# A selective-scan kernel: its spread DMAs, squares, comparisons and sums over states rearranged

## The chip, the core and the metric

One core of a Trainium2 chip runs the whole program. It has five instruction streams: TensorE (PE, matrix products into the accumulation memory PSUM), VectorE (DVE), ScalarE (ACT), GpSimd (POOL) and SyncE (SP, which only issues DMAs here). Each runs its instructions in the order written; semaphores order the engines against each other. The metric is the time of one execution on the device in microseconds (us); a lower time is better.

## What is computed

Two layers on 32 images of 96 channels and 48 x 48 pixels. The change touches only layer 0's scan part:

```python
x_conv = silu(dwconv(x_in @ in_proj_w.T + in_proj_b))      # b, 96, 48, 48
sim = cosine similarity of each pixel to the centre pixel  # b, 2304
sort_idx = argsort(-sim); inv_idx = argsort(sort_idx)
xseq = x_conv's pixels in the order sort_idx; xs = [xseq, flip(xseq)]
dts, Bs, Cs = split(xs @ x_proj_w); dts = softplus(dts @ dt_projs_w + bias)
def step(h, t):                                            # 16 states per channel
    h = exp(dt * A) * h + (dt * x) * B
    return h, sum over states of h * C
y = scan forwards + flip(scan backwards) + D * xs; y = y in the order inv_idx
yl = layernorm(y over channels); lc = silu(batchnorm(dwconv(x_conv)))
out = ((yl + lc) * softmax gate) @ out_proj_w.T
```

A quantised feed-forward layer follows, then a deformable convolution and a second feed-forward layer; these are pass two of the program.

## The kernel before

Pass one (`pass_one`) treats four images at once in a pipeline. While image i is scanned, image i+1 is ordered by similarity, image i+2 is normalised and convolved, and image i-1 is put back into pixel order and normalised. A lap of 72 steps does one image for each of these roles; each engine's code is one loop over the steps, in which the order of the calls is the order of the engine's queue. At which step a piece of work stands is written out by hand in constants (`E_NORM`, `O_CMP`, `NORM`, `CONV`, `DT_AT`, `BC_AT` and so on).

The scan has two directions, each cut into three thirds of 768 pixels: six rounds. A round has 12 steps, 4 groups of states by 3 groups of 32 channels. One step holds 4 states x 32 channels in 128 partitions and 768 pixels in columns. A step's work is: PE copies B's rows to the partitions (`replicate`, line 752, two products); DVE multiplies by dt*x (`drives`, 1149) and runs the recurrence (`recurrence`, 1165); ACT makes the decay (`decays`, 986) and keeps the last column (994); POOL multiplies the states by C (line 1368, tile hc); PE sums over the states (`add_state`, 763: one step, 96 output rows; or `add_states`, 775: three steps, 32 output rows each, in three row groups of the result). `add` takes the first form in rounds below `TOGETHER_FROM`, the second from there on, three steps after the weighting (`LAG`). DVE takes a round's sum (1176, 1180) in the third step of the next round. The buffers bind the engines: a decay has 3 buffers, a state h 4 (`HR`), a weighted state 5 (`HC`), and PE writes the copied rows of step s into the bank that step s-2's recurrence freed.

Before a round, its step sizes are prepared at the step in `DT_AT`: PE (701), ACT (925 to 936), DVE (1128), ACT (940), POOL (1292, 1297: dt in tile rel; 1302: dt*x in tile one_e). SP then spreads them over the partitions (`spread`, 618): for each of 3 channel groups 4 DMAs of 32 rows, first for dt (dtr), then for dt*x (dxr). C's rows reach the partitions by 4 DMAs for each group of three steps (`spread_c`, 638). The B/C products stand at `BC_AT` (708, 950, 951, 1139, 955, 956, 1306, 960).

Ordering an image: PE turns its rows (steps 0 to 5), DVE compares every pixel's similarity with 128 others at a time in 18 comparisons of 2304 down to 128 columns (1241, from `O_CMP`), POOL makes the masks for equal values (1331, 1334: `ties`), PE counts (867, 870), DVE takes the rank (1228), POOL scatters rows by indirect DMA (1316). Putting back the previous image: POOL gathers 18 tiles, two a step, from step 7 on (1354); at `E_NORM` ACT squares all 18 (1070) into the comparisons' memory, DVE reduces them (1258), ACT and DVE make the factor (1073 to 1075, 1261, 1263), ACT scales (1079), PE turns (741). The comparisons wait for that reduce. Normalising (797, 801, 1009 to 1019, 1196 to 1201) runs three steps a chunk from `NORM`; the convolution's nine taps (812) three a step from `CONV`, three steps a chunk. Pass two (`pass_two`) is a separate block with memory of its own.

## Time and profile before

| What | us |
|---|---|
| Median of 3 runs | 18248.87 (18233.88 to 18252.44) |
| The profiled execution | 18395.5 |
| Its span, first to last instruction | 18392.4 |
| Busy in the span: DVE, PE, POOL, ACT | 14108.2, 13268.3, 12335.6, 8908.6 |
| Granted clock of PE, mean | 0.826 of 2.4 GHz |

Times in the profile are us unless marked ns, from the span's start. Busy is the time in which an engine has an instruction at work; matmuls overlap, and their ends are modelled, so a busy PE is not one at its peak. "x <- y" after an idle time names the engine, tile and line whose end released the wait; "issue" is idle time for which the profile shows no releaser. An fp32 product counts as two records. The granted clock is PE's, as a share of its upper level.

### The profile page before, as it was taken

What the parts mean: (1) busy time and instruction counts of PE and PEld (TensorE: products, weight loads), DVE (VectorE), ACT (ScalarE), POOL (GpSimd) and SP (SyncE); (2) the same over time, 40 slices, a digit from 0 to 9 for tenths busy, and PEclk for the clock granted to TensorE, in tenths of its full rate; (3) what the DMA queues carried; (4) which work ended last, traced back from release to release, by engine and by line L of the source; (5) the groups of instructions that cost most, each with busy time, mean ns of one, the idle gap of its engine ahead of it and who ended that gap; (6) DMA issues with size and microseconds to landing.
All of it is one profiled execution on the core that took longest, in us unless ns stands there. A gap on an engine that the chain in (4) does not pass through costs nothing. (4 is left out here: it accounts for less than half of the span.)

```text
span 18392.4 us, 187064 instructions
## 1 busy us (share of the span) xinstructions
PE 13268.3 (72%) x52714; PEld 6518.8 (35%) x53295; DVE 14108.2 (77%) x18932; ACT 8908.6 (48%) x16476; POOL 12335.6 (67%) x10756
## 2 busy tenths in 40 slices
PE   6777777777777777777776366666666666666665
PEld 3333333333334333433332133333333333333332
DVE  4788888888878888888877277777777777777777
ACT  4556565655555555555554244444444444444442
POOL 3777777777777777777777266666666666666665
PEclk8899999999999999999988577777777777777776
DMA  2333333333333333333333355555555555555554
GB/s 53 96 99 99 98 99 97 101 96 100 96 95 101 97 101 97 101 97 100 98 95 94 88 159 160 158 157 157 154 159 159 158 160 160 161 158 155 158 159 130
DMA packets 1297950, 2235.15 MB, mean 122 GB/s; under 512 B 713341, under 2 KB 759125, under 8 KB 1284629
## 3 DMA queue, kind: packets, MB, share of 16 engines
q1 hardware_dynamic: 896022, 1090.20, 22.8%
q0 software_dynamic: 368640, 1076.24, 20.6%
q10 hardware_dynamic: 32256, 56.64, 1.0%
q8 instruction: 441, 7.23, 0.2%
q14 instruction: 591, 4.84, 0.1%
HBM read 1493.27 MB, written 275.76 MB: 96 GB/s over the span
## 5 line engine op out<-in xcount | busy, mean ns | idle before, releaser
L1608 POOL DMA_INDIRECT G<-corners,idx x5184 | 4929.0, 951 | 3260.6 <-issue 1407.9
L1368 POOL TENSOR_TENSOR hc<-h,crep 128x768 f32<-128x768 f32 x2304 | 4177.3, 1815 | 2245.5 <-DVE h L1165 1086.8
L1149 DVE TENSOR_TENSOR ps<-dxr,ps 128x768 f32<-128x768 f32 x2304 | 2192.2, 951 | 1274.4 <-PE ps L752 1103.9
L1165 DVE TENSOR_TENSOR_SCAN h<-decay,carry,ps 128x768 f32<-128x768 f32 x1536 | 2777.0, 1808 | 90.6 <-ACT decay L986 37.5
L763 PE MATMUL ps<-hc,sel 128*96 128x512 f32 (+1 forms) x6144 | 2431.7, 521 | 474.9 <-POOL hc L1368 362.7
L986 ACT ACTIVATE decay<-dtr,a_neg 128x768 f32<-128x768 f32 x2304 | 2121.5, 927 | 522.3 <-DVE h L1165 504.4
L1897 DVE TENSOR_TENSOR G<-G,ps 128x1152 f32<-128x1152 f32 (+1 forms) x1152 | 1724.8, 1497 | 0.0
L1639 PE MATMUL ps<-cols_t,w_def 128*96 128x384 f32 x3456 | 1443.5, 583 | 316.2 <-ACT prow L1827 298.9
L752 PE MATMUL ps<-bq,pick 128*128 128x256 bf16 (+1 forms) x4027 | 1083.8, 342 | 795.3 <-DVE h L1165 496.2
L763 PEld LDWEIGHTS ps<-hc,sel 128*96 128x96 f32 x6144 | 972.7, 174 | 1678.5 <-issue 1058.8
L883 PE MATMUL ps<-xcp,w_local 128*96 128x384 f32 x3456 | 1459.0, 544 | 130.3 <-ACT local_c L1054 130.3
L1910 DVE TENSOR_TENSOR ps<-ps,G 128x384 f32<-128x384 f32 (+1 forms) x2304 | 1408.2, 611 | 47.5 <-DVE ps L1910 0.4
L1165 DVE TENSOR_TENSOR_SCAN h<-decay,ps 128x768 f32<-128x768 f32 x768 | 1343.9, 1750 | 66.5 <-ACT decay L986 25.9
L1782 ACT ACTIVATE sq<-ps 96x384 f32<-96x384 f32 x576 | 280.0, 486 | 2167.4 <-issue 1085.2
L812 PE MATMUL ps<-xnp,w_conv 128*96 128x384 f32 x3456 | 1250.0, 499 | 16.3 <-DVE xnp L1201 13.4
L1776 ACT ACTIVATE cols_t<-ps 128x512 f32<-128x512 f32 (+1 forms) x1728 | 834.1, 484 | 809.6 <-PE ps L1626 398.2
L1626 PE MATMUL ps<-ident,G 128*128 128x128 f32 x5184 | 1055.3, 323 | 101.8 <-DVE G L1912 40.2
L1639 PEld LDWEIGHTS ps<-cols_t,w_def 128*96 128x96 f32 x3456 | 664.2, 198 | 1030.2 <-issue 670.4
L1626 PEld LDWEIGHTS ps<-ident,G 128*128 128x128 f32 x5184 | 819.9, 171 | 520.2 <-issue 407.3
L994 ACT ACTIVATE carry<-h 128x1 f32<-128x1 f32 x1536 | 302.3, 197 | 1374.1 <-DVE h L1165 1359.6
L752 PEld LDWEIGHTS ps<-bq,pick 128*128 128x128 bf16 x4608 | 403.1, 102 | 1557.5 <-issue 601.5
L1741 PE MATMUL ps<-sel_off,offc 96*128 96x27 f32 x1152 | 280.5, 393 | 868.0 <-ACT offc L1837 861.9
(235 smaller groups left out, 24443.8 us busy)
## 6 DMA issues: line engine op xcount, KB each, us to landing
crep<-c_rows SPq DMA_DIRECT2D x3072, 96.0 KB
dtr<-rel SPq DMA_DIRECT2D x2304, 96.0 KB
dxr<-one_e SPq DMA_DIRECT2D x2304, 96.0 KB
corners<-prow SPq DMA_DIRECT2D x1536, 72.0 KB
G<-corners,idx POOLq DMA_INDIRECT x5184
x_in<-in_x SPq DMA_DIRECT2D x32, 864.0 KB
local_all<-local_c ACTq DMA_DIRECT2D x192, 144.0 KB
sim<-sorted_rows SPq DMA_DIRECT2D x32, 864.0 KB, 6.8
```

Source lines behind the costliest of these rows:

```text
L752: m = pe.matmul(wide(bank_of("step", s), P)[:, a:b], Wt["pick"][:, ng, :], M["tall"]["bq"][:, q % 2, a:b], start=True, stop=True)
L763: m = pe.matmul(wide(BY, C)[:, a:b], Wt["sel"][:, cg, :], hc[:, v % HC, a:b], start=(v % ROUND == 0), stop=(v % ROUND == ROUND - 1))
L883: m = pe.matmul(ps[0:C, BV, 0:CH], Wt["w_local"][:, t, :], M["tall"]["xcp"][:, 8 * c + t // 3:8 * c + t // 3 + 8, t % 3:t % 3 + W], start= ...
L986: act.activation(decay[:, s % 3, :], dtr[:, q % 2, cg, :], ACT.Exp, scale=Wt["a_neg"][:, direction(q)[0], ng, cg:cg + 1]).then_inc(S["s_de ...
L1149: dve.tensor_tensor(drive, dxr[:, q % 2, cg, :], drive, ALU.mult).then_inc(S["s_drive"], 1)
L1165: dve.tensor_tensor_scan(along(h[:, v % HR, :], k), along(decay[:, v % 3, :], k), along(wide(bank_of("step", v % STEPS), P), k), first, AL ...
L1368: pool.tensor_tensor(hc[:, v % HC, :], h[:, v % HR, :], crep[:, g % CRING, :], ALU.mult).then_inc(S["s_weighted"], 1)
L1608: pool.indirect_dma_start(M["G"][:, slot(g), k, :], None, table(r), bass.IndirectOffsetOnAxis(M["idx"][side(r)][:, t, k:k + 1], 0)).then_i ...
L1626: m = pe.transpose(ps[:, BT + n % 2, (k % 4) * P:(k % 4 + 1) * P], M["G"][:, slot(t - 1), k, 0:P], ident[:])
L1639: m = pe.matmul(ps[0:C, BN, 0:CH], Wt["w_def"][:, k, :], M["cols"][:, of_e(w)[1] % 2, k, :], start=(k == 0), stop=(k == TAPS - 1))
L1897: dve.tensor_tensor(rows[:, :, 1:], rows[:, :, 1:], by[:, :, 1:].unsqueeze(3).to_broadcast([P, n, CORNERS - 1, C]), ALU.mult).then_inc(S[" ...
L1910: dve.tensor_tensor(acc[:, 0:n], acc[:, 0:n], rows[:, :, q], ALU.add).then_inc(S["p_half"], 1)
```

## The change

- A step's 128 rows are ordered by channel, then state, where they were by state, then channel. The selection tables pick and sel, and the load of a_log, follow. With that order one DMA spreads a channel group: `spread` issues 3 in place of 12, `spread_c` 1 in place of 4.
- The sums over states are made in three row groups at once in all six rounds; the weighted state has 6 buffers.
- The gathered rows are squared in thirds, at steps 13, 16 and 19, by ACT with its accumulator into var_y; the reduce on DVE is gone. Each third of the gathers has a semaphore. The factor is made at steps 20 and 21, the scaling stands at 22 to 24.
- The comparisons write 8-bit numbers, start at step 17 and no longer wait for the squares; ties have 6 buffers and start at step 16; ranks and scatters come two steps sooner.
- Normalising starts at step 38, the convolution at 44, in four parts a chunk (3, 2, 2, 2 taps). The first B/C product moves from step 3 to 4.

```diff
-    state = np.repeat(np.arange(N).reshape(NG, NG), GS, axis=1)
+    state = np.tile(np.arange(N).reshape(NG, NG), (1, GS))
...
-HC = 5
-TOGETHER_FROM = 4
+HC = 6
+TOGETHER_FROM = 0
...
-E_NORM = 17
+E_SQUARE = (13, 16, 19)
+E_NORM = 20
...
-O_CMP = 19
+O_CMP = 17
+O_TIE = O_CMP - 1
+TIES = 6
...
-NORM = 40
+NORM = 38
 CONV = NORM + 6
+CONV_TAPS = (0, 3, 5, 7, TAPS)
...
-BC_AT = (3, 16, 27, 38, 51, 63)
+BC_AT = (4, 16, 27, 38, 51, 63)
...
                 for g in range(CG):
-                    for j in range(NG):
-                        sp.dma_start(rep[j * GS:(j + 1) * GS, q % 2, g, :],
-                                     src[g * GS:(g + 1) * GS, :]).then_inc(S[f"{done}{g}"], 16)
+                    sp.dma_start(rep[:, q % 2, g, :], src[g * GS:(g + 1) * GS, :].unsqueeze(1).to_broadcast([GS, NG, SC])
+                                 ).then_inc(S[f"{done}{g}"], 16)
...
-                for j in range(NG):
-                    n = NG * (g % NG) + j
-                    sp.dma_start(crep[j * GS:(j + 1) * GS, g % CRING, :],
-                                 dram["c"][q % 2, n:n + 1, :].partition_broadcast(GS)).then_inc(S[f"s_crep{g % CRING}"], 16)
+                n = NG * (g % NG)
+                sp.dma_start(crep[:, g % CRING, :], dram["c"][q % 2, n:n + NG, :].unsqueeze(0).to_broadcast([GS, NG, SC])
+                             ).then_inc(S[f"s_crep{g % CRING}"], 16)
...
+                if s in E_SQUARE:
+                    i = E_SQUARE.index(s)
+                    act.wait_ge(S[f"e_gather{i}"], (lap[0] + 1) * each_gather)
+                    if past("e_sq") + i:
+                        act.wait_ge(S["e_sq"], past("e_sq") + i)
+                    for t in range(TPS * i, TPS * (i + 1)):
+                        m = act.activation(M["e_squares"][:, t % TPS, :], ended[:, t, :], ACT.Square,
+                                           accum_out=M["var_y"][:, t:t + 1])
+                    m.then_inc(S["e_sq"], 1)
...
-                    act.activation(e_squares, ended[:], ACT.Square).then_inc(S["e_sq"], 1)
...
                     dve.tensor_scalar(M["cmp"][:, t % 2, t * P:L], sim[:, t * P:L], dist[:, t:t + 1],
                                       float(t * P - L), ALU.is_ge, ALU.add,
-                                      accum_out=M["not_after"][:, t:t + 1]).then_inc(S["o_cmp"], 1)
+                                      accum_out=M["not_after"][:, t:t + 1], saturate=False).then_inc(S["o_cmp"], 1)
...
-                    dve.wait_ge(S["e_sq"], past("e_sq") + 1)
-                    dve.tensor_reduce(var_y[:], e_squares, AX.X, ALU.add).then_inc(S["e_var"], 1)
-                if n == 3:
                     dve.wait_ge(S["e_root"], past("e_root") + 1)
...
-                    if t >= 2:
-                        pool.wait_ge(S["o_ranked"], past("o_ranked") + t - 1)
+                    if t >= TIES:
+                        pool.wait_ge(S["o_ranked"], past("o_ranked") + t - TIES + 1)
```

## Rows read from the trace of the kernel before

**Rows 1.** Windows of the whole span: length, busy us (instructions) by engine, clock, DMA.
```profile
2443.10:9223.10 6780.00, 5313.26 (x23162) 2617.43 (x23568) 5527.28 (x5237) 3876.84 (x6360) 5096.47 (x3829) 0.92 0.38 98
10340.00:18392.40 8052.40, 5439.38 (x18967) 2680.17 (x18966) 6014.93 (x11212) 3228.35 (x7168) 4929.01 (x5184) 0.72 0.55 155
```

**Rows 2.** The same view, six stretches of one image: steps 0, 9, 18, 36, 48, 64 on.
```profile
3364.94:3400.78 35.84, 35.63 (x188) 22.51 (x191) 27.56 (x27) 21.27 (x43) 20.47 (x12) 0.98 0.27 80
3400.78:3444.33 43.55, 30.09 (x104) 14.18 (x104) 29.16 (x24) 22.81 (x38) 39.20 (x31) 0.93 0.51 127
3444.33:3532.57 88.24, 68.93 (x352) 33.78 (x357) 79.15 (x83) 36.81 (x64) 63.73 (x61) 0.86 0.36 94
3532.57:3584.21 51.64, 34.90 (x111) 15.59 (x113) 40.84 (x45) 30.93 (x54) 45.59 (x33) 0.97 0.36 99
3584.21:3646.77 62.56, 55.08 (x224) 25.91 (x226) 52.92 (x53) 51.45 (x76) 41.66 (x28) 1.00 0.38 98
3646.77:3672.94 26.17, 18.35 (x87) 8.27 (x88) 21.79 (x17) 13.22 (x18) 21.10 (x14) 0.74 0.38 91
```

**Rows 3.** DVE's waits, 2443.1 to 9223.1: who, whom, us in total, times, longest.
```profile
DVE ps L1149 <- PE ps L752: 734.3, 683, 7.4
DVE var_y L1258 <- ACT cmp L1070: 139.5, 22, 6.4
DVE mag L1128 <- ACT one_e L936: 100.4, 21, 6.1
DVE ps L1149 <- DMA dxr<-one_e: 81.2, 23, 4.2
```

**Rows 4.** Groups by line (busy us, mean ns | idle before): steps 0 to 8; steps 48 to 63.
```profile
L763 PE MATMUL ps<-hc,sel 128*96 128x512 f32 (+1 forms) x28 | 10.2, 486 | 0.0
...
L812 PE MATMUL ps<-xnp,w_conv 128*96 128x384 f32 x92 | 32.5, 488 | 0.4 <-DVE xnp L1201 0.4
```

**Rows 5.** Timeline of PE in step 57: start us, us, engine, line, operation, tiles.
```profile
3623.75 1.49 PE L775 MATMUL ps<-hc,sel 128*32 128x512 f32 x12
3625.17 2.18 PE L812 MATMUL ps<-xnp,w_conv 128*96 128x384 f32 x6
```

**Rows 6.** Timeline of SP's DMA issues in steps 8 to 12.
```profile
3399.10 7.72 SPq L618 DMA_DIRECT2D dtr<-rel  x12
3406.87 7.58 SPq L618 DMA_DIRECT2D dxr<-one_e  x12
3414.74 0.34 SPq L674 DMA_DIRECT2D x_in<-in_x  x1
```

**Rows 7.** DMA issues: count, KB each, median us from issue to landing.
```profile
scan_rows<-unit SPq DMA_DIRECT2D x96, 288.0 KB, 2.8
```

**Rows 8.** Timeline of POOL, ACT and DVE around step 17; brackets: idle before, and whose end.
```profile
3430.84 1.81 POOL L1368 TENSOR_TENSOR hc<-h,crep 128x768 f32<-128x768 f32 x1
3435.06 1.81 POOL L1368 TENSOR_TENSOR hc<-h,crep 128x768 f32<-128x768 f32 x1
3438.31 0.94 POOL L1354 DMA_INDIRECT unit<-scan_rows,rank  x1 [0.30 <-issue]
...
3440.78 1.64 ACT L1070 ACTIVATE cmp<-unit 128x1728 f32<-128x1728 f32 x1 [6.29 <-DMA unit<-scan_rows,rank]
...
3442.46 1.95 DVE L1258 TENSOR_REDUCE var_y<-cmp 128x18 f32<-128x1728 f32 x1 [6.30 <-ACT cmp L1070]
3447.37 2.60 DVE L1241 TENSOR_SCALAR_CACHE_REDUCE cmp<-sim,dist 128x2304 bf16<-128x2304 f32 x1
```

**Rows 9.** Groups by line, ACT, 2443.1 to 9223.1.
```profile
L1079 ACT ACTIVATE unit<-unit,root_y 128x96 f32<-128x96 f32 x396 | 111.7, 360 | 0.6
```

**Rows 10.** Instructions of line 1925 in pass two: duration ns min/median/max.
```profile
L1925 DVE TENSOR_TENSOR xq<-ps,rs x384: 543/554/555, 10302.9 to 18380.0; 96x384 fp8e5<-96x384 f32 x192
```

**Rows 11.** PE's waits, 2443.1 to 9223.1.
```profile
PE ps L867 <- POOL tie L1334: 363.7, 193, 3.7
PE ps L763 <- POOL hc L1368: 264.4, 177, 2.4
```

More of the change, by code:

```diff
@@ L299, in _ @@
                         dve.memset(M["xpad"][:, 1:PH - 1, 0:PW:PW - 1], 0.0)
-                        dve.memset(M["one"][:], 1.0)
+                        dve.memset(M["one"][:], 1.0).then_inc(F["f_one"], 1)
+                        dve.wait_ge(F["f_one"], 1)
+                        dve.tensor_copy(M["one8"][:], M["one"][:], saturate=False)
                 nc.all_engine_barrier()
@@ L476, in pass_one_memory @@
         tall=tall, x=low("x_in", [L]), xn=b("xnp", [P, PH, PW]), xpad=low("xcp", [PH, PW]), sim=b("sim", [P, L]),
-        rows=b("rows", [P, NT, C]), unit=b("unit", [P, NT, C]), cmp=b("cmp", [P, 2, L], BF16),
-        tie=b("tie", [P, 2, P], BF16), same=b("same", [P, P]), one=b("one", [P, 1], BF16), work=low("work", [3, CH]), local=b("local_c", [C, 2, CH]),
+        rows=b("rows", [P, NT, C]), unit=b("unit", [P, NT, C]), cmp=b("cmp", [P, 2, L], FP8),
+        tie=b("tie", [P, TIES, P], BF16), same=b("same", [P, P]), one=b("one", [P, 1], BF16),
+        one8=b("one8", [P, 1], FP8), e_squares=b("e_squares", [P, NT // NSC, C], BF16), work=low("work", [3, CH]), local=b("local_c", [C, 2, CH]),
         zpart=b("zpart", [C, NCH]), rlen=b("rlen", [P, NT]), root_x=b("root_x", [P, NT]), dist=b("dist", [P, NT]),
@@ L513, in pass_one, with gathered @@
     dtr, dxr, crep, decay, h, hc = (M[n] for n in ("dtr", "dxr", "crep", "decay", "h", "hc"))
+    each_gather = 16 * NT // NSC
+    def gathered(eng, laps_done):
+        for i in range(NSC):
+            eng.wait_ge(S[f"e_gather{i}"], laps_done * each_gather)
     chunk = lambda c: slice(c * CH, (c + 1) * CH)
@@ L650, in store_rows @@
                 if E and i == 1:
-                    sp.wait_ge(S["e_gather"], past("e_gather") + 16 * NT)
+                    gathered(sp, lap[0] + 1)
                 tiles = slice(TPS * c, TPS * (c + 1))
@@ L688, in _ @@
                 for g in range(CG):
-                    sp.wait_ge(S[f"s_dtr{g}"], laps * 16 * NG * R)
-                    sp.wait_ge(S[f"s_dxr{g}"], laps * 16 * NG * R)
+                    sp.wait_ge(S[f"s_dtr{g}"], laps * 16 * R)
+                    sp.wait_ge(S[f"s_dxr{g}"], laps * 16 * R)
         @block.tensor
@@ L801, in normalise @@
                     pe.matmul(ps[0:C, BS, 0:CH], Wt["mean"][:], M["tall"]["work"][:, 2, :], start=True, stop=True).then_inc(S["n_var"], 1)
-                c, part = sub_chunk(s, CONV, 3)
+                c, part = sub_chunk(s, CONV, CPARTS)
                 if c is not None:
@@ L810, in normalise @@
                             pe.wait_ge(S["o_local"], past("o_local") + NCH)
-                    for t in range(3 * part, 3 * part + 3):
+                    for t in range(CONV_TAPS[part], CONV_TAPS[part + 1]):
                         m = pe.matmul(ps[0:C, BV, 0:CH], Wt["w_conv"][:, t, :],
@@ L814, in normalise @@
                                       start=(t == 0), stop=(t == TAPS - 1))
-                    if part == 2:
+                    if part == CPARTS - 1:
                         m.then_inc(S["n_conv"], 1)
@@ L1019, in normalise @@
                     act.activation(newton, inv, ACT.Square).then_inc(S["n_inv"], 1)
-                c, part = sub_chunk(s, CONV, 3)
-                if c is not None and part == 2:
+                c, part = sub_chunk(s, CONV, CPARTS)
+                if c is not None and part == CPARTS - 1:
                     act.wait_ge(S["n_conv"], past("n_conv") + c + 1)
@@ L1224, in order @@
                     if j == 0 and E:
-                        dve.wait_ge(S["e_gather"], past("e_gather") + 16 * NT)
+                        gathered(dve, lap[0] + 1)
                     if j == 0 and lap[0]:
@@ L1235, in order @@
                         dve.wait_ge(S["o_sim"], past("o_sim") + NCH)
-                        if E:
-                            dve.wait_ge(S["e_var"], past("e_var") + 1)
                     if t >= 2:
@@ L1333, in ties @@
                     pool.wait_ge(S["o_same"], past("o_same") + t + 1)
-                    pool.tensor_tensor(M["tie"][:, t % 2, :], M["same"][:], Wt["before"][:],
+                    pool.tensor_tensor(M["tie"][:, t % TIES, :], M["same"][:], Wt["before"][:],
                                        ALU.mult).then_inc(S["o_tie"], 1)
             def pad(s):
-                c, part = sub_chunk(s, CONV + 3, 3)
+                c, part = sub_chunk(s, CONV + CPARTS, CPARTS)
                 if c is not None and part == 0:
@@ L1384, in _ @@
             if E:
-                pool.wait_ge(S["e_gather"], laps * 16 * NT)
+                gathered(pool, laps)
             if O:
```

46 lines of the change are left out of this document (21 added, 25 removed).

## Prediction

> **What bounds the kernel now.** I read the windows of the whole span first, then the windows of one image, then the waits of VectorE (DVE) and TensorE (PE), then short timelines. Between 2443.1 and 9223.1 us there are 22 images of 72 scan steps, so an image takes 6780 / 22 = 308.2 us; pass two, from about 10340 us on, takes 8052 us [rows 1] and holds no line of the change, so I leave it as it is. In pass one DVE is busy 5527 of 6780 us, GpSimd (POOL) 5096, PE 5313, ScalarE (ACT) 3877: no engine is full, and three are near it. The reader should see in the six stretches of one image (the one whose step 0 starts at 3364.94) that the bound moves [rows 2]: PE in steps 0 to 8 (35.63 busy of 35.84), POOL in 9 to 17 (39.20 of 43.55, plus the short gaps after each indirect DMA), DVE in 18 to 35 (79.15 of 88.24), POOL and DVE together in 36 to 47 (45.59 and 40.84 of 51.64), PE again in 48 to 63 (55.08 of 62.56), and none in 64 to 71. DVE's scans run through every step, so what an image can lose is DVE's idle time: 308.0 - 251.4 = 56.6 us. Its waits over the 22 images say whom it waits for [rows 3]: PE 734.3 / 22 = 33.4 us an image, the squares of the gathered rows 6.3, an exponential input of ACT 4.6, the spread of dt*x by DMA 3.7.
>
> **The change, part by part.**
>
> *Sums over states in three row groups.* In rounds 0 to 3 each step's sum is four records of 128x96; the 28 of steps 0 to 8 take 10.2 us, so 1.46 us a step [rows 4]. The form that rounds 4 and 5 already have does three steps in one go, 12 records of 128x32 in 1.49 us [rows 5]. An image's 48 single sums become 16 of these: 48 x 1.46 - 16 x 1.49 = 46 us off PE, of which only what lies in PE-bound stretches is on the path. Steps 0 to 8: seven sums go (10.2), two groups come (3.0), PE falls from 35.6 to 28.4, DVE has 27.6; I take 31 for the stretch, the 2.5 us over PE's work being the step-to-step coupling. Saved: 4.9 us. (Were PE's order to keep its old waits, 36; with none, 28.4.)
> The Trainium skill (TensorEngine Tiling (Array Packing), Key Properties) says that changing the tiling mode drains the engine, which speaks against switching to 32-column tiles every third step. Here the convolution behind such a group starts at 3625.17, before the group's modelled end at 3625.24 [rows 5]; the page gives no time for a drain; by the rule it would come 16 times an image, by the row it is under 0.1 us, 1.6 us an image at most and off the path, so nothing is added.
>
> *One DMA in place of four.* SyncE (SP) needs 7.72 us to issue the 12 DMAs of dt and 7.58 for the 12 of dt*x, 0.64 each, one spread after the other [rows 6]. A DMA's issue does not follow its size: x_in, an image of 96 x 2304 x 4 bytes or 864 KB, was issued in 0.34 us [rows 6]. So six merged DMAs should be issued in 6 x 0.64 = 3.8 us in place of 15.3. Landing: 288 KB take 2.8 us [rows 7]; a third is 128 x 768 x 4 bytes or 384 KB. The first third of dt*x then lands some 3 to 4 us after the product is made, not 9. Bounds: no gain, if one merged issue costs four old ones (2.5 us); and 11.5 us sooner at best. What waits for it: DVE at step 12 (3.7 us) and ACT, and through it DVE, at step 46 (4.6) [rows 3]. I take both as gone; next late at 46 is POOL, by my estimate 3 steps behind there.
>
> *Squares in thirds.* Today ACT waits 6.29 us in step 17 for the last gather, whose issue POOL ends at 3439.25, then squares all rows in 1.64 us; DVE stands 6.30 us behind ACT and then reduces for 1.95 [rows 8]. The change drops the reduce (1.95 off DVE) and puts the three waits at steps 13, 16 and 19. ACT's 18 squares of 128x96 have their nearest row in the 18 scalings: 0.36 us each [rows 9], six are 2.2 us; reading the accumulator shows in no row of ACT; I take nothing for it, and its bounds are those of the wait, below. POOL takes 4.22 us a step in the gathers (two issues and a weighting, from 3430.84 to 3435.06) [rows 8], DVE only about 3, so POOL lags: the gathers of POOL's step 9 end 25.3 us (six steps) before 3439.25, about 3413.9, land 1.5 later (3440.78 against 3439.25), and the squares end at about 3417.6; only then does ACT make the decay for step 14, which DVE, five steps of some 2.95 us past 3400.78, would want at 3415.5. New wait at step 14: about 3 us (bounds 0 and the old 6.3). The other two thirds come in time: 3440.8 + 2.2 = 3443 for a decay (step 20) that DVE, with comparisons in steps 17 to 19, needs at about 3447. Queued behind ACT's waits are only decays and the similarity copies. Net: 6.3 + 1.95 - 3 = 5.2 us.
>
> *8-bit comparisons, started two steps sooner.* The largest takes 2.60 us for 2304 columns from fp32 [rows 8]; an fp8 result of DVE from fp32 in pass two takes 0.55 us for 384 columns [rows 10], near the pace of the other fp32 lines, so I price fp8 at nothing. The 18 comparisons shrink evenly to 128 columns, about 18 x 1.4 = 25 us an image; a tenth of it either way, 2.5 us, is my bound. Two comparisons (5.2 us) move into the stretch of steps 9 to 17, where DVE idles 14.4 us, and fill part of what POOL's pace leaves; this shifts work and shortens steps 18 to 35.
>
> *Ties ahead, six buffers.* PE waits 363.7 / 22 = 16.5 us an image for POOL's ties and 12.0 for the weighted state in single sums [rows 11]. Ties are made one step sooner, up to six ahead, and PE meets the weighted state only every third step. DVE's wait behind this is part of the 9.1 us idle of steps 18 to 35 [rows 2]. Against it: PE's clock was 0.86 there with 68.9 us of work and falls with less. I keep 7.5 of 9.1.
>
> *Normalising two steps sooner, convolution in four parts.* The 92 records of convolution in steps 48 to 63 take 32.5 us [rows 4]. Spread over 24 steps instead of 18, 72 of them remain there: -7.1; sums -1.4; one chunk of normalising moves forward: PE -1.7, DVE -1.7. PE falls from 55.1 to 44.9, DVE from 52.9 to 51.2: DVE-bound. Steps 64 to 71 get 6.4 us of convolution where PE has 18.35 at a clock of 0.74 [rows 2].
>
> *Priced at nothing.* Six buffers of weighted states hold two groups of three, so POOL fills one while PE adds the other; without that cover POOL would wait one group, 1.49 us [rows 5], every third step. The new row order, the first B/C product one step later, the selection tables and the start-up loads change no duration that a row shows; the cover of the later product is PE's own work in steps 3 and 4, and if it fails, one product of 1.46 us lies on the path.
>
> **The sum**, for the image of rows 2, DVE's work plus the idle time that I leave in:
> - steps 0 to 8: 35.8 to 30.9
> - 9 to 17: 29.2 - 1.95 + 5.2 = 32.4, idle 5 (3 for the squares, 2 for POOL's pace): 43.6 to 37.4
> - 18 to 35: 79.15 - 5.2 = 74, idle 7.5: 88.2 to 81.5
> - 36 to 47: 40.8 + 1.8, idle 4.5 (was 10.8, less 5.5 of the late spread): 51.6 to 47.1
> - 48 to 63: 51.2, idle 6 (was 9.6): 62.6 to 57.2
> - 64 to 71: 26.2 to 26.8
> 308.0 becomes 280.9, so 27.1 us an image. With 32 images scanned, the last two in thinner stages, I count 31: 840 us. The profiled execution took 18395.5 us (span 18392.4), so 17555; the median of the runs shown, 18248.9, is 0.992 of it: 17415 us.
>
> **Rivals.**
> 1. *The spreads do not come sooner* (a merged DMA is as slow to issue or land as four). For: no row shows this form. Against: issue time ignores size in rows 6. The two stalls stay: 8.3 us less, 18.8 an image, 17670 us.
> 2. *POOL takes the bound.* Its work does not shrink: 231.8 us busy an image [rows 2] and some 8 us of gaps. Where POOL lags four steps, the scan waits for the weighting four back. Against: over a whole image it has 40 us of room. If steps 9 to 17 and 36 to 47 stay as long as today, the saving is 4.9 + 6.7 + 5.4 - 0.6 = 16.4, less nothing else: 17745 us.
> 3. *PE's clock, and slower.* With 46 us less work PE pauses more often, and the granted clock (0.92 mean, 0.74 in the light stretch of steps 64 to 71) [rows 1, 2] could go to its lower level, 1.2 GHz, for most of pass one. PE's 241 us at 0.92 are 222 at full clock, 176 after the change; an image then needs 176 / clock. It is slower than today only when that passes 308, so at a mean below 0.57; at 0.55 it is 320, 12 us more: 18250 + 12 x 31 = 18620 us. Against: in the lightest stretch the clock still was 0.74, and stretches in which PE is full run at 1.00. The Trainium skill (TensorE: Matmul & The Clock Gate, What's actually happening) has the gate follow how busy the engine was; the trace agrees (0.74 where PE is light, 1.00 where full), and the rule names this rival's mechanism.
> 4. *Nothing moves*: the gains fall where another engine is late anyway, within 0.2% of 18249.
>
> **How the numbers follow.** Forecast 0.66, rival 1 0.13, rival 2 0.13, rival 3 0.05, rival 4 0.03. About 0.2% is what a measurement can tell from no change. Forecast and rivals 1 and 2 are faster: 0.92, of which I give 0.02 to losses that the unseen forms might add: faster 0.90, same 0.04, slower 0.06. The forecast's own span: idle left in between 17 and 35 us gives 38 to 16 us saved, 17080 to 17760; rivals 1 and 2 lie in it; with the bounds of the fp8 form, of the ACT squares and of both rivals together (about 11 us saved) the upper end is 17920.
>
> **What would show it.** Right: no DVE wait for a square; waits on the spread at step 12 and on ACT at 46 under 1 us an image; SP's 24 issues as 6 in under 5 us; no 128x96 sums, PE about 195 us busy an image (more if the clock falls); an image near 281 us; pass two within 10 us of today. Wrong: merged issues of 2 us and more; DVE waiting for PE over 25 us an image at a granted clock under 0.8; ACT's third waits at steps 13 to 19 held by POOL for longer than 3 us each; comparisons over 2.6 us.

## The result, and the profile after

The changed kernel takes 18115.96 us (median of 4 runs, 18098.11 to 18131.75); the kernel before took 18250.65 us beside it. The ratio is 0.9923, with a 95% interval of 0.9908 to 0.9939: 0.8% faster. Forecast were 17415 us and a range of 17080 to 17920. The sign was right and the size was not: an image of the scan was to fall from 308.0 to 280.9 us, and over 24 images it fell from 308.2 to 304.1.

Windows of the profile after: the first line holds 24 images (it answers to the first of [rows 1]), the other six one image, cut as in [rows 2]. Columns: window, length, busy us (and instructions) of PE, PE's weight loads, DVE, ACT, POOL, then PE's granted clock, DMA share, GB/s.

```profile
1513.13:8810.60 7297.47, 5377.86 (x25707) 2337.48 (x25705) 6047.55 (x5688) 4285.75 (x7777) 5538.82 (x4177) 0.85 0.40 100
7595.47:7633.92 38.45, 35.77 (x192) 20.68 (x191) 27.46 (x26) 21.47 (x44) 21.15 (x13) 0.87 0.28 71
7633.92:7674.23 40.31, 24.22 (x115) 9.50 (x114) 31.91 (x27) 23.85 (x60) 35.87 (x30) 0.84 0.50 128
7674.23:7760.07 85.84, 59.83 (x345) 24.46 (x343) 74.08 (x81) 37.70 (x75) 66.83 (x65) 0.80 0.41 99
7760.07:7813.54 53.47, 34.93 (x120) 12.43 (x121) 43.57 (x41) 33.48 (x59) 45.97 (x31) 0.81 0.34 90
7813.54:7874.60 61.06, 50.10 (x207) 21.33 (x206) 53.03 (x50) 46.39 (x71) 38.61 (x26) 0.94 0.39 101
7874.60:7899.33 24.73, 20.39 (x102) 8.90 (x100) 21.78 (x16) 15.36 (x20) 21.48 (x15) 0.86 0.54 118
```

7297.47 / 24 = 304.1 us an image. What the reader is to see: PE has 46 us less to do at full clock, yet its busy time fell only from 241 to 224 us (some 2% of its records are missing in the trace before), while the granted clock fell from 0.92 to 0.85. DVE's work has not shrunk (252.0 us an image, 251.2 before), although its reduce is gone. Its idle time fell from 57.0 to 52.1 us. Steps 0 to 8 and 36 to 47 are longer than in [rows 2].

DVE's waits over these 24 images (who, whom, us in total, times, longest), to be set against [rows 3]:

```profile
DVE ps L1165 <- PE ps L764: 876.4, 662, 6.7
DVE h L1181 <- ACT decay L998: 134.2, 105, 4.5
DVE mag L1144 <- ACT one_e L948: 60.3, 20, 4.1
```

The wait for the copies of B's rows is 876.4 / 24 = 36.5 us an image (33.4 before); the forecast's "wrong" mark for it was 25. The wait for a square and that for the DMA of dt*x have left the list; the decays stand in it with 5.6 us, of which 2.9 come at step 14, behind the squares, and the exponential input with 2.5 (4.6 before).

Pass two is untouched. From the last recurrence to the end it took 8276 us in the profile before and 8133 in the profile after, but 8111 to 8245 in the profiles of the experiments, none of which changes it; so that difference isn't the change's, and I compare images of pass one. The last recurrence of pass one ends at 10116.9 us before and at 9997.0 after: 120 us sooner.

Lengths of the stretches in us (before and after are means of 24 images):

| Steps | before | forecast | after | off by |
|---|---|---|---|---|
| 0 to 8 | 35.1 | 30.9 | 38.9 | 8.0 |
| 9 to 17 | 43.6 | 37.4 | 41.0 | 3.6 |
| 18 to 35 | 88.2 | 81.5 | 84.8 | 3.3 |
| 36 to 47 | 51.8 | 47.1 | 53.7 | 6.6 |
| 48 to 63 | 62.5 | 57.2 | 60.7 | 3.5 |
| 64 to 71 | 27.1 | 26.8 | 24.9 | -1.9 |

Of the 23.2 us by which an image is longer than forecast, 2.4 are DVE's work; the rest is its idle time, 52.1 us where the sum leaves some 31. No single place holds the miss, so the experiments take it place by place. I judge them by the length of an image, the length of 24 images divided by 24, which doesn't hang on pass two. Ratios are to the kernel before in the same batch; it took 18339, 18253 and 18355 us in the three batches of experiments, so times of different batches can't be compared.

### The profile page after: what moved, and what is told of

Read it like the earlier page. It is cut to its first block and busy times, and to the rows that moved or that the text cites. A ratio compares the mean times of both kernels' runs of the same rounds, so it can differ in the third digit from the quotient of the medians.

```text
span 18130.0 us, 183102 instructions
## 1 busy us (share of the span) xinstructions
PE 12624.6 (70%) x53295; PEld 5797.2 (32%) x53295; DVE 14138.6 (78%) x18901; ACT 8995.5 (50%) x17596; POOL 12317.9 (68%) x10756
## 5 line engine op out<-in xcount | busy, mean ns | idle before, releaser
L764 PE MATMUL ps<-bq,pick 128*128 128x512 bf16 (+1 forms) x4608 | 1339.0, 379 | 1294.9 <-DVE h L1181 958.1
L787 PE MATMUL ps<-hc,sel 128*32 128x512 f32 (+1 forms) x9216 | 1561.1, 641 | 286.2 <-POOL hc L1379 285.7
L895 PE MATMUL ps<-xcp,w_local 128*96 128x384 f32 x3456 | 1614.8, 593 | 0.6
L1921 DVE TENSOR_TENSOR ps<-ps,G 128x384 f32<-128x384 f32 (+1 forms) x2304 | 1407.2, 611 | 47.1
L824 PE MATMUL ps<-xnp,w_conv 128*96 128x384 f32 x3456 | 1331.5, 515 | 78.9 <-ACT x_in L1035 78.7
L1255 DVE TENSOR_SCALAR_CACHE_REDUCE cmp<-sim,dist 128x2304 fp8e5<-128x2304 f32 (+8 forms) x576 | 844.1, 1467 | 5.4 <-ACT sim L1057 3.6
```

The source lines that it names most:

```text
L764: m = pe.matmul(wide(bank_of("step", s), P)[:, a:b], Wt["pick"][:, ng, :], M["tall"]["bq"][:, q % 2, a:b], start=True, stop=True)
L787: m = pe.matmul(wide(BY, C)[GS * cg:GS * (cg + 1), a:b], Wt["sel"][:, 0, 0:GS], hc[:, (v - CG + 1 + cg) % HC, a:b], start=(ng == 0), stop= ...
L895: m = pe.matmul(ps[0:C, BV, 0:CH], Wt["w_local"][:, t, :], M["tall"]["xcp"][:, 8 * c + t // 3:8 * c + t // 3 + 8, t % 3:t % 3 + W], start= ...
L1921: dve.tensor_tensor(acc[:, 0:n], acc[:, 0:n], rows[:, :, q], ALU.add).then_inc(S["p_half"], 1)
```

## The experiments

### The first B/C product back at step 3

```diff
-BC_AT = (4, 16, 27, 38, 51, 63)
+BC_AT = (3, 16, 27, 38, 51, 63)
```

> The kernel after with one constant undone: the first B/C product of a round is made at step 3 again, not at step 4, where the turning back of the previous image (also at step 4) takes the other pair of banks. Theory 'order': the 4.8 us that DVE waits for the copied rows of step 4 come from these two products meeting, since the copies need a bank that ACT empties last. Steps 3 to 8 then fall from 29.2 to about 25.7 us (their length in the kernel before), an image from 304.1 to 300.6, the time by about 108 us to 18010. Theory 'clock': the copies are late in these steps because PE runs at its lower level; then the place of the product changes under 1 us an image and the time stays within 40 us of 18116.

The place is seen in the profile after. Timelines of DVE, PE and ACT around step 4 (start us, us, engine, line, operation; in brackets the idle time before and whose end released it):

```profile
7607.04 1.74 DVE L1181 TENSOR_TENSOR_SCAN h<-decay,ps 128x768 f32<-128x768 f32 x1
7607.93 1.48 PE L733 MATMUL ps<-centring,y 96*128 96x96 f32 x12
7609.24 1.46 PE L720 MATMUL ps<-xs,w_bc 128*96 128x512 f32 x4
7611.44 0.78 ACT L963 ACTIVATE cq<-ps 32x768 f32<-32x768 f32 x1
7612.59 0.23 ACT L982 ACTIVATE unit<-ps 128x96 f32<-128x96 f32 x1
7612.87 0.50 PE L764 MATMUL ps<-bq,pick 128*128 128x512 bf16 x2 [2.17 <-ACT unit L982]
7613.41 0.96 DVE L1165 TENSOR_TENSOR ps<-dxr,ps 128x768 f32<-128x768 f32 x1 [4.63 <-PE ps L764]
```

PE turns the previous image's rows back (line 733) and makes the B/C product (720) one after the other. Together they take both pairs of banks. The copies of that step (764) come third and wait until ACT has emptied first the product's pair and then that of the turning (line 982): PE stands for 2.17 us, DVE for 4.63. With the product at step 3, 24 images and steps 0 to 8 of one:

```profile
1507.34:8727.95 7220.61, 5309.52 (x25302) 2320.03 (x25708) 6041.96 (x5688) 4285.21 (x7777) 5535.18 (x4177) 0.85 0.40 101
3308.65:3344.08 35.43, 33.35 (x181) 18.83 (x184) 27.56 (x26) 21.44 (x44) 21.19 (x13) 0.90 0.26 73
```

7220.61 / 24 = 300.9 us, where theory "order" said 300.6; ratio to before 0.9878 (0.9862 to 0.9895). The move of one constant, which the prediction priced at nothing or at 1.46 us, cost 3.2 us of every image.

### Single sums again, and grouped sums alone

```diff
-TOGETHER_FROM = 0
+TOGETHER_FROM = 4
```

> The kernel after with single sums again in rounds 0 to 3 (and six buffers). 46 us of PE's work an image come back. Theory 'clock': the grouped sums only made PE pause and its granted clock fall from 0.92 to 0.85 in pass one, so with the work back the clock is again above 0.90 and the image is 302 to 306 us (304.1 now): time 18050 to 18180. Theory 'order': the groups took real work off the path and other places in PE's queue ate the gain; then the image grows by 5 us or more, time 18270 or more.

```diff
 # in the kernel before
-TOGETHER_FROM = 4
+TOGETHER_FROM = 0
```

> The kernel before with grouped sums in all six rounds and nothing else changed (five buffers stay). Theory 'clock': 46 us less of PE's work an image, but the granted clock in pass one falls from 0.92 to 0.88 or less, DVE's wait for the copied rows stays at 31 to 37 us an image, and the image is 306 to 309 us: time within 60 us of 18249. Theory 'order': PE's work was the bound in steps 0 to 8 and 48 to 63, and the image falls by 5 us or more: time 18100 or less.

24 images of the first; then 24 images of the second and its steps 0 to 8:

```profile
1518.16:8765.71 7247.55, 5782.41 (x25269) 2841.30 (x25700) 6045.96 (x5688) 4292.54 (x7777) 5533.37 (x4177) 0.93 0.40 100
1513.64:8883.40 7369.76, 5353.20 (x25276) 2369.56 (x25706) 6060.49 (x5712) 4219.54 (x6937) 5559.70 (x4177) 0.84 0.38 99
6739.83:6773.69 33.86, 32.18 (x186) 18.93 (x188) 27.56 (x26) 21.45 (x44) 21.18 (x13) 0.95 0.32 88
```

With 46 us of PE's work put back the changed kernel's image is 302.0 us, 2.1 shorter, at a clock of 0.93; its ratio to before is 0.9910 (0.9891 to 0.9929). With that work taken out of the kernel before, the image goes from 308.2 to 307.1, at a clock of 0.84 where it was 0.92; ratio 0.9983 (0.9973 to 0.9992). Steps 0 to 8, where 4.9 us were forecast, lost 0.6 (mean of 24 images). So the grouped sums gain 1 us of an image in one kernel and lose 2 in the other, as theory "clock" expected. Whether the clock is why was still open, and I put the two edits together.

### Both edits together, and work for PE that does nothing

> The kernel after with the first B/C product at step 3 and single sums in rounds 0 to 3: the two edits that each shortened the image (304.1 to 300.9 and to 302.0) together. Theory 'clock': the two gains have different places (steps 3 to 8, and the clock in the rest), so they add: image 298 to 299.5, granted clock 0.92 or more, ratio to before 0.984 or less. Rival 'order': with single sums back PE is the bound in steps 0 to 8 again, and the image is no shorter than that of the first B/C product alone, 300.9 or more.

```diff
 # with BC_AT = (3, ...)
             wait_free(pe, "step", s)    # ahead of it:
+            if s % ROUND >= 6 and (9 <= s < 48 or s >= 64):
+                for _ in range(2):
+                    pe.matmul(ps[:, BY + 1, 256:256 + P], ident[:], ident[:], start=True, stop=True, ...)
```

> The kernel after with the first B/C product at step 3, and in 27 of the 72 steps (the second half of a round, steps 9 to 47 and 64 to 71) two products of 128x128 fp32 more, whose result nobody reads, ahead of the copies of the B rows: 27 x 0.43 us, some 12 us more work of PE at full clock. Theory 'clock': the granted clock of steps 9 to 47 rises from 0.79 to 0.83 or more, and DVE waits less for the copies although PE has more to do: image 300.5 or less (300.9 without). Rival 'order': the added work stands ahead of the copies and delays them; image 302 to 306, whatever the clock does.

The added products write to columns that nobody reads, but in a bank of the sums, which are not the right ones in this kernel. 24 images of each:

```profile
1503.94:8721.99 7218.05, 5822.67 (x25701) 2817.29 (x25700) 6058.79 (x5689) 4298.24 (x7777) 5546.18 (x4177) 0.93 0.40 101
1500.36:8709.78 7209.42, 5475.51 (x28294) 2641.43 (x28293) 6034.46 (x5688) 4285.61 (x7777) 5533.64 (x4177) 0.88 0.41 101
```

The two edits don't add: 300.8 us at a clock of 0.93, against 300.9 at 0.85 with grouped sums; ratio 0.9881 (0.9865 to 0.9898). Work that does nothing raised the clock from 0.85 to 0.88 and left the image at 300.4; ratio 0.9863 (0.9847 to 0.9880). All marks of theory "clock" came: 0.83 in steps 9 to 47 (0.79 without), DVE's wait for the copies down from 32.3 to 29.7 us, and an image under 300.5. But its 0.5 us lie in steps 0 to 8 and 48 to 63, where nothing was added; steps 9 to 47, where most of the work is, take 180.8 us (180.4 without; means of 24), so other waits took the place of those for the copies. A higher clock that comes with more work is thus worth next to nothing: PE's clock and PE's work can rise together by a tenth and the image stays. And the reading of PE as "the bound" falls with it. No run changes the clock alone.

### What the copies wait for

> The kernel after with the first B/C product at step 3, and with two of the nine taps of the local convolution alone (24 of 108 records an image; 84 are left out, some 41 us of PE at full clock, 2 to 4 records a step in steps 0 to 35). Theory 'banks': PE's work is not what the copies wait for in steps 0 to 8; the 2.3 us at step 3 and the 1.2 at step 2 stay, the stretch falls from 35.0 to no less than 33.5. Rival 'load': PE's queue is the bound there; the stretch falls to 31.5 or less (DVE has 27.5), as was forecast for it with the grouped sums. In steps 18 to 35, where 2.9 and 1.4 us at steps 34 and 35 stand behind these records, I expect 2 to 4 us less by either theory.

```diff
                     for t in range(LTAPS * part, min(LTAPS * part + LTAPS, TAPS)):
+                        if 0 < t < TAPS - 1:
+                            continue
```

> The kernel after with the first B/C product at step 3, and without the turning of the previous image's gathered rows in steps 23 to 25: its three products, which use the two pairs of banks that the copies of the B rows use, are left out, and ACT makes its output from a weight in SBUF instead of those banks, so that ACT's work and the DMAs stay. Theory 'banks': DVE's wait for the copies is set by the steps in which another product takes a turn at the two pairs, because the copies of that step then have to wait for the end of the recurrence just before it; 0.92, 0.75 and 1.38 us at steps 23, 24 and 25 are of this kind. They fall to 0.2 or less each, and steps 18 to 35 from 84.1 to 81.8 or less, the image from 300.9 to 298.5 or less. Rival 'load': the copies are late because PE's queue is long or its clock low; 18 turned tiles are 3 to 4 us of its work in 84, and the waits stay above 0.5 us each, the stretch above 83.2.

```diff
-                if s in eback_at:
-                    end_back(eback_at[s])
...
-                    act.activation(eout[i % 2], wide(bank_of("eback", i), C), ACT.Identity,
+                    act.activation(eout[i % 2], Wt["w_local"][0:C].rearrange("p t c -> p (t c)")[:, 0:SC], ACT.Identity,
...
```

In the second edit the waits of ACT and POOL for the turning are made waits for the scaling ahead of it.

24 images of the kernel without most of the local convolution and its steps 0 to 8; then 24 images of the one without the turning, and its steps 18 to 35:

```profile
1501.39:8724.01 7222.62, 4902.45 (x23306) 2084.62 (x23689) 6027.63 (x5689) 4288.78 (x7778) 5550.85 (x4177) 0.78 0.40 101
7218.61:7254.95 36.34, 31.73 (x167) 18.97 (x168) 27.46 (x27) 22.17 (x45) 20.46 (x12) 0.77 0.26 76
1492.54:8622.96 7130.42, 5200.76 (x24862) 2250.03 (x25269) 6038.67 (x5689) 4284.94 (x7777) 5552.05 (x4177) 0.85 0.41 102
7516.87:7597.44 80.57, 52.63 (x317) 20.49 (x321) 73.38 (x81) 37.79 (x75) 65.84 (x62) 0.78 0.42 106
```

Without 84 of the 108 records of the local convolution an image takes 300.9 us, as it did with them. PE's busy time fell from 221 to 204 us, its clock from 0.85 to 0.78, and steps 0 to 8 grew by 1.6 us (mean of 24); of the waits at steps 2 and 3, 3.5 us together, 3.2 stay. The 2 to 4 us that I expected in steps 18 to 35 by either theory came to 0.6. Theory "load", which asked for a fall to 31.5 us in steps 0 to 8, is out in that form. The clock of these steps fell with the work, from 0.93 to 0.75, so the run doesn't part a shorter queue from a slower one.

Without the turning, which is 18 records of PE, the image fell by 3.8 us, to 297.1, and steps 18 to 35 from 84.1 to 80.8 (means). These are DVE's instructions in steps 22 to 25 with the turning (the kernel with the product at step 3), and then PE's copies for the first of these waits:

```profile
3407.46 1.80 DVE L1181 TENSOR_TENSOR_SCAN h<-decay,carry,ps 128x768 f32<-128x768 f32 x1
3410.18 0.96 DVE L1165 TENSOR_TENSOR ps<-dxr,ps 128x768 f32<-128x768 f32 x1 [0.92 <-PE ps L764]
3415.33 0.96 DVE L1165 TENSOR_TENSOR ps<-dxr,ps 128x768 f32<-128x768 f32 x1 [0.74 <-PE ps L764]
3420.98 0.96 DVE L1165 TENSOR_TENSOR ps<-dxr,ps 128x768 f32<-128x768 f32 x1 [1.30 <-PE ps L764]
...
3409.32 0.82 PE L764 MATMUL ps<-bq,pick 128*128 128x512 bf16 x2 [1.10 <-DVE h L1181]
```

And the same steps without it:

```profile
7537.75 1.80 DVE L1179 TENSOR_TENSOR_SCAN h<-decay,carry,ps 128x768 f32<-128x768 f32 x1
7539.48 0.93 DVE L1163 TENSOR_TENSOR ps<-dxr,ps 128x768 f32<-128x768 f32 x1
7543.78 0.93 DVE L1163 TENSOR_TENSOR ps<-dxr,ps 128x768 f32<-128x768 f32 x1
7548.85 0.96 DVE L1163 TENSOR_TENSOR ps<-dxr,ps 128x768 f32<-128x768 f32 x1 [0.74 <-PE ps L764]
```

Theory "banks" holds. The copies have two pairs of banks and normally wait for the recurrence of two steps earlier. Where another product (dt, B/C, a turning) takes a turn, as it does in 21 of the 72 steps, the copies of that step have to wait for the recurrence of the step just before: it ends at 3409.26, the copies start at 3409.32, and DVE, which has nothing else, stands for 0.92 us. Two of three such waits are gone with the turning. The third fell from 1.30 to 0.74 and not to the 0.2 that I expected; what holds it isn't shown. The same waits stand, to the hundredth, in the kernel before, in that one with grouped sums, and in the changed kernel with the product at step 3 and either form of sums: 2.32 us at step 3, 0.74 at 60, 0.59 at 64. In the kernel before these 21 steps hold 22.5 of the 34.6 us of such waits (idle time without a named releaser included), in the kernel with the product at step 3 19.7 of 32.3. Nearly all of the forecast's saving was idle time of DVE, these waits are the largest part of that, and no part of the change takes their cause away. Taking it away was tried at three of the 21 steps alone.

### POOL in steps 9 to 17

> The kernel after with the first B/C product at step 3, and with every second of the 18 gathers of the previous image's rows left out (nine issues of about 1.15 us with their gaps, 10 us of POOL in steps 9 to 17, and their DMAs). Theory 'POOL': POOL is the bound of steps 9 to 17 (38.2 busy and some 4 of gaps in 42.7 us); the stretch falls by 4 us or more to 38.7 or less, the image to 297.5 or less. Rival 'copies and squares': the stretch is held by DVE's waits for the copies and for the decay behind ACT's squares at step 15 wherever POOL is; it falls by less than 2 us.

```diff
-    each_gather = 16 * NT // NSC
+    each_gather = 16 * NT // NSC // 2
...
-                    for t in range(GATHERS * g, GATHERS * (g + 1)):
+                    for t in range(GATHERS * g, GATHERS * (g + 1), 2):
```

Steps 9 to 17 of one image, first of the kernel with the product at step 3, then with half of the gathers:

```profile
3344.08:3386.61 42.53, 28.18 (x118) 11.05 (x118) 33.36 (x25) 23.96 (x60) 38.05 (x33) 0.75 0.51 130
...
5924.47:5961.87 37.40, 25.84 (x117) 9.76 (x117) 33.76 (x27) 24.03 (x60) 31.68 (x25) 0.82 0.54 135
```

DVE's waits for a decay over 24 images, in the same order:

```profile
DVE h L1181 <- ACT decay L998: 170.5, 98, 6.3
...
DVE h L1181 <- ACT decay L998: 70.2, 77, 2.4
```

The stretch falls by 4.9 us (42.7 to 37.8, means), the image by 6.9 to 293.9; ratio 0.9754 (0.9737 to 0.9770). With all gathers POOL is busy 38.05 of 42.53 us, and the gaps after its issues fill the rest; with half of them DVE, 33.76 of 37.40, is the busiest. Theory "POOL" holds: 37.4 us is what was forecast for this stretch, and it took 6 us less of POOL to get there. The way is the squares: DVE's idle time in the stretch fell by 5.1 us, of which 3.9 are the decay at step 14 behind ACT's squares (4.4 to 0.5) and 1.8 the copies, while the DMA of dt*x took 0.5 more. POOL issues the gathers late, ACT waits for their rows, and DVE for ACT. The rows' transfers were halved with their issues, so the run doesn't part the two.

### The merged DMAs alone

```diff
 # in the kernel before: the new row order, one DMA for C's rows too, and
-                    for j in range(NG):
-                        sp.dma_start(rep[j * GS:(j + 1) * GS, q % 2, g, :],
-                                     src[g * GS:(g + 1) * GS, :])...
+                    sp.dma_start(rep[:, q % 2, g, :], src[g * GS:(g + 1) * GS, :].unsqueeze(1).to_broadcast([GS, NG, SC]))...
```

> The kernel before with the row order by channel and the merged DMAs (3 in place of 12 for dt and for dt*x, 1 in place of 4 for C) alone. Theory 'spread': the two stalls of the kernel before that wait for the spread of dt*x (3.7 us at step 12, 4.5 at step 46) shrink to less than half together, and at least 3 of the 8.2 us come out of the image: 308.2 to 305 or less, ratio to before 0.990 or less. Rival 'next late': the waits named DMA or ACT shrink as much, but the copies of PE or POOL are late in the same steps, and the image falls by under 1.5 us, ratio 0.995 or more.

24 images and steps 36 to 47 of one; then DVE's two waits for the spread:

```profile
1508.96:8838.44 7329.48, 5798.35 (x25708) 2821.30 (x25706) 6046.64 (x5713) 4226.12 (x6937) 5564.33 (x4177) 0.93 0.39 99
1983.45:2033.21 49.76, 36.60 (x114) 16.17 (x114) 41.30 (x43) 30.84 (x54) 44.61 (x33) 0.93 0.37 96
```
```profile
DVE mag L1126 <- ACT one_e L934: 71.4, 18, 5.4
DVE ps L1147 <- DMA dxr<-one_e: 59.5, 24, 4.2
```

305.4 us an image, 2.8 less than before; ratio 0.9953 (0.9937 to 0.9970). The two waits are 3.0 and 2.5 us an image; 8.2 became 5.5, where the forecast had them gone. But the first of them gave nothing: at step 12 DVE waits 1.2 us less for the DMA and at step 13 1.2 us more for the copies, and steps 9 to 17 stay at 43.6 us. The image's 2.8 us come from steps 36 to 47 (1.8) and 48 to 71 (0.9). So theory "spread" (3 us and a ratio of 0.990) didn't come in full, and "next late", whose ratio of 0.995 came, is right for step 12. Why it isn't more shows in the changed kernel's profile: the issues of a spread (ns, least, median, most), the issues of dt*x ahead of step 46, and ACT's wait for their landing:

```profile
L631 SPq DMA_DIRECT2D dtr<-rel x576: 547/597/2927, 268.6 to 9936.8; - x192
L631 SPq DMA_DIRECT2D dxr<-one_e x576: 542/1116/3419, 272.7 to 9942.8; - x192
```
```profile
7791.12 3.98 SPq L631 DMA_DIRECT2D dxr<-one_e  x3
...
7800.68 0.94 ACT L948 ACTIVATE one_e<-mag,ones 96x768 f32<-96x768 f32 x1 [3.38 <-DMA dxr<-one_e]
```

By position in the spread the medians are 0.55, 0.60 and 2.59 us for dt, 0.54, 0.77 and 2.42 for dt*x: the third issue is held. A spread is issued in 3.8 to 4.1 us, where it took 7.6 [rows 6]. Yet ahead of step 46 ACT, which waits for the last landing, starts 5.7 us after the last issue (1.65 before), and from the end of the product to ACT's start it is 9.75 us; it was 10.46 (medians). So half the time for issuing brought 0.7 us. The spread moves 1152 KB in either form; that these bytes are what takes the time is likely, but no run changed them.

### Normalising and convolution where they were

```diff
-NORM = 38
-CONV_TAPS = (0, 3, 5, 7, TAPS)
+NORM = 40
+CONV_TAPS = (0, 3, 6, TAPS)
```

> The kernel after with the first B/C product at step 3, and with normalising and convolution where the kernel before had them (from step 40 and 46, three parts a chunk). It measures one term of the forecast, in which the earlier and thinner convolution was worth 5.4 us in steps 48 to 63, against 0.6 us lost in steps 64 to 71. If it is worth that: steps 48 to 63 go from 60.5 back to 62.5 or more, the image from 300.9 to 303 or more. If PE's lower clock eats it: within 1 us of 300.9, with a higher granted clock in steps 48 to 63 (over 0.98) than without.

24 images, steps 36 to 47 and steps 48 to 63:

```profile
1489.16:8712.44 7223.28, 5424.46 (x25707) 2351.33 (x25706) 6042.92 (x5688) 4289.54 (x7777) 5552.32 (x4177) 0.83 0.40 101
3749.71:3801.37 51.66, 31.98 (x112) 10.80 (x112) 43.48 (x40) 31.46 (x56) 46.12 (x31) 0.83 0.36 93
3801.37:3862.41 61.04, 54.32 (x228) 24.73 (x228) 52.88 (x53) 50.80 (x75) 39.67 (x27) 1.00 0.40 100
```

301.0 us against 300.9: the move is worth nothing as a whole; ratio 0.9878 (0.9861 to 0.9894). It makes steps 0 to 8 and 36 to 47 0.7 and 1.7 us longer and steps 48 to 63 and 64 to 71 0.5 and 2.2 shorter (means). The second case of the expectation came, with the clock at 1.00 in steps 48 to 63 (0.96 with the move).

### DVE held by POOL

> The kernel after with the two-input operation of DVE in the step sizes (mag from one_e and mag, both in SBUF) replaced by a one-input one on mag, which leaves out the correction of the rounding in the softplus. Theory 'lock': this line takes 1.74 us on average instead of 0.95 because DVE cannot run it while a tensor operation of POOL is under way: in the traces it ends 0.81 to 0.83 us after that operation's end. With one input it is then under 1.0 us in every round, 4 to 5 us an image less of DVE, of which I expect 3 on the path: image 301, time about 18020. Rival: the line is slow for another reason (the DMAs into SBUF at the time), and the one-input form is as slow in rounds 3 to 5, over 1.5 us: time within 40 us of 18116.

```diff
-  dve.scalar_tensor_tensor(out=mag[:], in0=one_e[:], scalar=-1.0, in1=mag[:], op0=ALU.add, op1=ALU.subtract)...
+  dve.tensor_scalar(mag[:], mag[:], 0.0, None, ALU.mult)...
```

This line explains why DVE's work didn't shrink: it took 1.07 us on average before and 1.74 after. Timelines of DVE and POOL ahead of step 37 in the changed kernel, and of the same place with one input:

```profile
7762.59 2.87 DVE L1144 SCALAR_TENSOR_TENSOR mag<-one_e,mag 96x768 f32<-96x768 f32 x1
7762.82 1.81 POOL L1379 TENSOR_TENSOR hc<-h,crep 128x768 f32<-128x768 f32 x1
```
```profile
4677.81 2.37 DVE L1144 TENSOR_SCALAR mag<-mag 96x768 f32<-96x768 f32 x1
4677.94 1.82 POOL L1378 TENSOR_TENSOR hc<-h,crep 128x768 f32<-128x768 f32 x1
```

DVE ends 0.83 us after POOL's weighting ends (7765.46 against 7764.63). Where a weighting runs beside it, it ends 0.81 to 0.83 us after that. In the kernel before, the line met POOL later in its weighting, or not at all. The Trainium skill (SBUF — State Buffer, Who interferes with whom) says that an instruction of DVE with two inputs in SBUF contends with one of POOL that reads SBUF for a shared pair of ports, that one of the two is then blocked in full, and that the one issued first has the ports. The trace agrees on the block; here DVE's record starts 0.23 us ahead of POOL's, and DVE is held all the same. In the whole run it is held 38 times with a lead of 0.04 to 0.53 us, and not held in the five cases with a lead of 0.69 us or more.

My expectation for one input was half wrong: that form takes 0.55 us alone, but it is held as well (it ends 0.42 us after POOL's) and is 1.32 us on average. The same page of the Trainium skill has one-input forms contend in DVE's fast modes, and 0.55 us for 768 columns against 0.95 fits that. The image fell to 300.6 (7215.44 us for 24), by 3.4 us, and DVE's work by 2.7; ratio 0.9884 (0.9867 to 0.9901).

### The softplus in one instruction

```diff
-  act.activation(one_e[:], mag[:], ACT.Identity, bias=ones)          # ACT, line 948
-  act.activation(one_e[:], one_e[:], ACT.Ln)                         # ACT, 952
+  act.activation(one_e[:], mag[:], ACT.Ln, bias=ones)                # after the wait for the spread
...
-  dve.scalar_tensor_tensor(out=mag[:], ...)                          # DVE, 1144
-  pool.tensor_tensor(mag[:], one_e[:], mag[:], ALU.subtract)         # POOL, 1303
-  pool.tensor_tensor(rel[:], rel[:], mag[:], ALU.add)
+  pool.tensor_tensor(rel[:], rel[:], one_e[:], ALU.add)
```

> The kernel after with the first B/C product at step 3, and with the softplus made as Ln(exp(-|x|) + 1) in one instruction of ACT; the correction of the rounding of that sum is left out, and with it DVE's two-input line (10.4 us an image with its locks), POOL's subtraction (10.9) and ACT's addition (5.6). If DVE's work is what an image's length follows, it falls by the 10 us of that line: 300.9 to 290 to 293, ratio to before about 0.970. If waits elsewhere take over, by the 3.2 us that the one-input line alone gave and little more: 296 to 298.

24 images, and steps 36 to 47 of one:

```profile
1457.12:8352.63 6895.51, 5136.42 (x25301) 2292.18 (x25708) 5776.37 (x5544) 4179.93 (x7634) 5242.96 (x4033) 0.87 0.42 106
5646.73:5692.92 46.19, 31.56 (x119) 11.24 (x122) 38.26 (x40) 32.22 (x57) 41.58 (x30) 0.89 0.41 103
```

287.3 us an image, 13.6 less than with the product at step 3 alone and more than either case I gave; 17686 us, ratio 0.9637 (0.9621 to 0.9653). It is the fastest kernel here, and faster than the one before and the changed one. DVE's work falls by 11.1 us and its idle time by 2.5. Steps 36 to 47 fall by 7.2: 4.7 us are the two lines of DVE that stood there, and the input that ACT could only write once the last spread had landed, for which DVE stood 2.9 us, is gone; that wait now stands ahead of the logarithm, two steps later. POOL and ACT lose an instruction too, and no run parts their share from DVE's. It gives up the correction of the rounding of 1 + exp(-|x|).

## Why the prediction was wrong, step by step

- **The bound of steps 0 to 8 and 48 to 63** failed, and with it the grouped sums' 4.9 us. I read PE as the bound because it was busy 35.63 of 35.84 us. Taking 46 us of its work out of the kernel before moved steps 0 to 8 by 0.6 us, and taking 41 out of the changed one (the product at step 3) left the image at 300.9. With the grouped sums DVE still stands idle for 7.0 us of steps 0 to 8 (7.6 before, 3.3 left in the sum), 6.1 of them for the copies. So the real term was the forecast's "2.5 us of step-to-step coupling", and it was too small; that PE fills the time that the two pairs of banks leave it is how I read its busy time.
- **The first B/C product at step 4**, priced at nothing with a bound of 1.46 us, cost 3.2 us. I named PE's work as its cover and not the banks, nor that the turning stands at the same step.
- **One DMA in place of four** was mis-sized. Issues: 7.9 us for two spreads where I put 3.8 (15.3 before). Landing: I put 3 to 4 us from the product to the first third, "not 9"; in the changed kernel it is 5.4 ahead of step 12 (8.9 before) and 5.3 ahead of step 46 (5.3 before), where ACT needs all three and gets them 0.7 us sooner. By itself the change gave 2.8 us where I put 8.2 for the two stalls, so rival 1, with none of it, was nearer. In steps 36 to 47 DVE is idle for 10.4 us where the sum leaves 4.5.
- **Squares in thirds** held: DVE's reduce is gone, ACT squares a third in 1.7 us (2.2 forecast), and the new wait for a decay is 2.9 us at step 14 (3 forecast there). The mechanism is right; the number owes something to luck, since steps 0 to 8 were 8.0 us longer than forecast and gave POOL time: with the product back at step 3 the wait is 4.4.
- **Steps 9 to 17** failed on POOL. I had written that POOL is busy 39.20 of 43.55 us there, and still let the stretch fall to 37.4 by DVE's sum. DVE's work came as forecast (32.6, 32.4), but it is idle for 8.5 us where I left 5. Rival 2, by which the stretch stays at 43.6, was nearer: 41.0, and 42.7 with the product back at step 3.
- **8-bit comparisons** held: 1467 ns on average over the 18 (1469 before), 2.60 us the largest. Their earlier start and the earlier ties shifted DVE's work as said (73.9 us in steps 18 to 35, 74 forecast), but 11.0 us of idle time stayed where I left 7.5; 3.3 of it is the turning's.
- **Normalising and convolution** as a whole gave 0.1 us (5.4 and -0.6 forecast). The chunk of normalising that was to take 1.7 us of DVE's work out of steps 48 to 63 did not: that work is 53.1 us (52.9 before, 51.2 forecast).
- **DVE's work** was a sum of durations from the trace of before. One of them, 1.07 us, depends on where POOL stands; it became 1.74, 4 us an image, twice what dropping the reduce gave; 2.7 of the 4 fall in steps 36 to 47.
- **The clock** fell to 0.85 and not to the 0.55 of rival 3. PE's copies take 0.5 us at the upper level and 0.82 at the lower, so it takes something back: at step 23 of the kernel before, DVE waits 0.59 us for them in the images with the upper level there and 0.92 in those with the lower. The copies made at the lower level rose from 14% to 28%; if every one delayed DVE by 0.33 us, that would be 3.4 us an image, an estimate for the copies alone. No run parts the clock from the rest, so it stays open how much it took. What holds steps 48 to 63 at 60.7 us beyond the banks wasn't tried.

The marks that I had set told it: SP's issues over 5 us, the third merged issue over 2 us, PE at 224 and not 195, DVE's wait for PE over 25 us (that mark also asked for a clock under 0.8, and it was 0.85 in pass one).

## What to carry to other kernels

An engine that is busy all through a stretch need not be its bound: look at what its consumer waits for, and whether that instruction itself waits for a buffer. Before work is moved to another step, list who takes a turn at the same buffers in that step. And a stretch can't become shorter than its second-busiest engine allows; take the largest of them before summing up the first.

## What the runs showed of the hardware

- DVE's line on 96x768 in SBUF, with two inputs or with one, is held until POOL's weighting ends (0.82 us past it with two, 0.42 with one), even where its record starts up to 0.5 us ahead. The comparison of 2304 columns from SBUF took 2.60 to 2.61 us whether POOL worked beside it for 0.5 us of that or for all of it.
- The third of three DMAs in a row was held at its issue on SP: 0.55, 0.60 and then 2.59 us for 384 KB each, on the way from one place in SBUF to another. Twelve of 96 KB took 0.6 us each.
- Taking work from PE lowered its granted clock in step: 0.92 to 0.84 without the single sums, 0.85 to 0.78 without the local convolution; its busy time fell by 18 and 17 us where 46 and 41 us of full-clock work had gone. A step's copies take 0.5 us at the upper level and 0.82 at the lower.
